# Value products near the diagonal for 8 queries at a time, and no padding of TensorE's program

**Profiler page.** The page is one execution under the profiler, slowest core; times in us unless marked ns, Lnnn a source line. Parts: engine busy times, 40 slices in busy tenths (PEclk is TensorE's granted clock), DMA queues, the critical chain, the costliest instruction groups (busy, mean ns, idle before and its releaser), DMA issues. The chain is left out here.

```text
span 1522.0 us, 75140 instructions
## 1 busy us (share of the span) xinstructions
PE 1325.6 (87%) x32698; PEld 895.9 (59%) x32698; DVE 1111.2 (73%) x2461; ACT 797.9 (52%) x1408; POOL 541.3 (36%) x552
## 2 busy tenths in 40 slices
PE   2785399999999999988989899999999999999887
PEld 1352256666666666655668565666666666666555
DVE  7684378888888888887764676777777767777762
ACT  1332135655665666655541455665666555656544
POOL 3453212222222222222434244444444444444423
PEclk9897559999999999999995799999999999999999
DMA  4444546666556555554564566666666666666532
GB/s 97 138 142 138 159 158 200 200 207 193 186 183 191 190 176 183 181 184 153 174 189 145 160 183 182 183 192 198 186 183 196 183 176 180 190 183 183 149 104 58
DMA packets 167209, 260.10 MB, mean 171 GB/s; under 512 B 33980, under 2 KB 89397, under 8 KB 166886
## 3 DMA queue, kind: packets, MB, share of 16 engines
q1 hardware_dynamic: 155414, 248.46, 52.5%
q0 software_dynamic: 11472, 6.83, 3.7%
HBM read 145.14 MB, written 112.37 MB: 169 GB/s over the span
## 5 line engine op out<-in xcount | busy, mean ns | idle before, releaser
L1408 DVE TRANSPOSE_TENSOR_REDUCE tops<-PS 128x16 f32<-128x512 f32 x1024 | 689.7, 699 | 190.1 <-PE PS L697 183.9
L1096 ACT ACTIVATE PT<-PS 128x512 f32<-128x512 f32 x1024 | 590.2, 596 | 423.4 <-PE PS L697 416.1
L697 PE MATMUL PS<-Qs,Ks 73*32 73x512 bf16 (+29 forms) x11904 | 666.4, 322 | 66.8 <-DVE tops L1408 45.6
L697 PEld LDWEIGHTS PS<-Qs,Ks 73*32 73x32 bf16 (+1 forms) x11904 | 308.9, 97 | 266.7 <-DVE tops L1408 94.0
L697 PE MATMUL PS<-PT,Vst 128*9 128x256 f32 (+7 forms) x7552 | 345.4, 286 | 12.6 <-issue 12.1
L638 POOL COPY WP<-PT 128x768 f32<-128x768 f32 x128 | 105.3, 822 | 645.4 <-ACT PT L1096 460.9
L697 PE MATMUL PS<-WT,eye 96*32 96x96 bf16 (+2 forms) x4352 | 294.7, 206 | 0.2 <-issue 0.2
L697 PEld LDWEIGHTS PS<-PT,Vst 128*9 128x9 f32 x7552 | 187.8, 91 | 82.6 <-issue 32.3
L697 PEld LDWEIGHTS PS<-WT,eye 96*32 96x32 bf16 x4352 | 186.8, 99 | 22.5 <-issue 1.2
L657 POOL TENSOR_TENSOR ajp<-dq_s,ajp 128x508 bf16<-128x508 f32 x128 | 147.3, 1151 | 10.4
L626 POOL DMA_INDIRECT acc_d<-XNA,tok_i x64 | 100.8, 1575 | 78.8 <-DMA acc_d<-XNA,tok_i 66.2
(11 more groups left out here) (199 smaller groups left out, 1025.9 us busy)
## 6 DMA issues: line engine op xcount, KB each, us to landing
aj_d<-ajp SPq DMA_DIRECT2D x64, 768.0 KB
WT<-aj_d SPq DMA_DIRECT2D x192, 256.0 KB
dq_d<-dq_e SPq DMA_DIRECT2D x64, 512.0 KB, 5.3
dq_s<-dq_d SPq DMA_DIRECT2D x64, 512.0 KB, 3.9
TOE<-toe_d SPq DMA_DIRECT2D x33, 768.0 KB, 5.8
q_stack<-PT SPq DMA_DIRECT2D x24, 256.0 KB, 2.5
Qs<-q_stack SPq DMA_DIRECT2D x64, 96.0 KB
Ks<-k_stack SPq DMA_DIRECT2D x64, 96.0 KB
```

The costliest lines, as they stand in the source:

```text
L697: return pe.matmul(o, l, r, start=start, stop=stop, skip_group_check=True)
L1096: act.activation(PT[:, TILE + N * J + 512 * half:TILE + N * J + 512 * half + 512], PS[:, 2 + u % 2, :], ACT.Exp).then_inc(s2_read, 1)
L1408: dve.tensor_reduce(tops[:, (h + 1) % 2, s // 2, 16 * (s % 2):16 * (s % 2) + 16], PS[:, s % 2, :].rearrange("p (c i) -> p c i", i=TILE), A ...
```

**Timings so far.**

| | before |
|---|---|
| time, median of 3 runs | 1525.88 us (1518.67, 1525.88, 1528.88) |
| span of the profiled execution | 1522.0 us |
| TensorE matmuls busy | 1325.6 us (87%) |
| VectorE busy | 1111.2 us (73%) |
| ScalarE busy | 797.9 us (52%) |
| GpSimd busy | 541.3 us (36%) |
| instruction fetches (queue q8) | 264 packets, 4.33 MB |
| DMA, all queues | 260.10 MB, mean 171 GB/s |

**Task.**

```python
idx = clip(j - i, -31, 31) + 31                 # 63 buckets, one for each pair of query i and key j
attn = q @ k.T + take(q @ rpe_k_table, idx) + take(k * scale @ rpe_q_table, idx).T
attn = softmax(attn)
out = attn @ v
S = segment_sum(attn over j, by idx)            # N x 63 for each query
out = out + einsum("inbh,hnd->bhid", S, rpe_v_table)
```

**Patch.**

`near` makes the products for 8 queries at a time in two column groups of 64 instead of 4 queries in four groups of 32: 16 inner products and 8 at the edges, where 32 and 16 were. The moving operand and the output have 64 columns (56 at the edges) instead of 32 (28), and the stationary operand has 64 columns instead of 32. The edge products now alternate between the two groups; before, 8 went to one group and then 8 to another. The masked tile `Ym` is 512 columns instead of 256. The four products that add it read a strided 256 of them each. All `pause` calls are gone. On SyncE the store of `dq_e` to `dq_d` stands ahead of the store of `ajp` to `aj_d` instead of at the end of the iteration.

```diff
-        Ym = sb("Ym", [P, 256])
-        ysel = sb("ysel", [P, 4, HD])
-        ymask = sb("ymask", [P, 4])
+        Ym = sb("Ym", [P, 512])
+        ysel = sb("ysel", [P, 2, HD])
+        ymask = sb("ymask", [P, 8])
@@ SyncE, iteration
+                if on(4):
+                    sp.wait_ge(dq_copied, h + 5)
+                    wait(sp, dq_in, 16 * (h + 4))
+                    sp.dma_start(dq_d[:, 64:64 + N], dq_e[:, :]).then_inc(dq_out, 16)
                 if on(3):
                     t = h + 3
                     sp.wait_ge(aj_parts, 2 * t + 2)
...
                     load_w2(sp, 0)
-                if on(4):
-                    sp.wait_ge(dq_copied, h + 5)
-                    wait(sp, dq_in, 16 * (h + 4))
-                    sp.dma_start(dq_d[:, 64:64 + N], dq_e[:, :]).then_inc(dq_out, 16)
@@ TensorE
-            def pause(count):
-
-                for _ in range(count):
-                    pe.sem_inc(paced, 1)
-
             pe.sem_inc(fin_psum, 1)
-            pause(START)
@@ TensorE, near
-                for b, k in [(8 + 8 * q + a, 0) for a in range(8) for q in range(4)] + [(b, -1) for b in range(8)] + [(b, 1) for b in range(40, 48)]:
-                    to = (b - 8) % 32
-                    q, a = to // 8, to % 8
+                for b, k in [(4 + 8 * g + a, 0) for a in range(8) for g in range(2)] + [(b, k) for a in range(4) for b, k in ((a, -1), (20 + a, 1))]:
+                    g, a = divmod((b - 4) % 16, 8)
                     J0, J1 = max(0, -k), min(NJ, NJ - k)
-                    ins = mm(PS[TILE * q:TILE * q + TILE, 6, 32 * a + 4 * (J0 + k):32 * a + 4 * (J1 + k)],
-                             TOE[:, SPAN - 4 * b - 4:SPAN - 4 * b, :].rearrange("p a b -> p (a b)"), WP[:, J0:J1, 4 * b:4 * b + 4],
+                    ins = mm(PS[64 * g:64 * g + 64, 6, 64 * a + 8 * (J0 + k):64 * a + 8 * (J1 + k)],
+                             TOE[:, SPAN - 8 * b - 8:SPAN - 8 * b, :].rearrange("p a b -> p (a b)"), WP[:, J0:J1, 8 * b:8 * b + 8],
                              start=k == 0 and a == 0)
@@ TensorE, slot 15
-                            ins = mm(PS[TILE * q:TILE * q + HD, 4 + (c - 1) % 2, 0:256], ysel[:, q, :], Ym[:, :], start=False)
+                            ins = mm(PS[TILE * q:TILE * q + HD, 4 + (c - 1) % 2, 0:256], ysel[:, q // 2, :],
+                                     Ym[:, :].rearrange("p (t n) -> p t n", t=NJ)[:, :, TILE * (q % 2):TILE * (q % 2) + TILE], start=False)
@@ TensorE, end of each slot
-                    if s == 11 and h in (-4, -3, -2):
-                        pause(RAMP)
-                    if s >= 12 and h >= 0:
-                        spare = BLOCK - PER_HEAD - (EXTRA if j_r == 2 else EXTRA + 1 if h == LISTS else 0)
-                        pause(spare // 4 + (s - 12 < spare % 4))
@@ TensorE, expert stage
-                pause(9)
@@ VectorE, slot 13
-                        dve.tensor_tensor(Ym[:, :].rearrange("p (t a x) -> p a t x", t=NJ, x=4),
-                                          PS[:, 6, 0:256].rearrange("p (a t x) -> p a t x", t=NJ, x=4),
-                                          ymask[:, :].unsqueeze(1).unsqueeze(1).broadcast_to([P, 8, NJ, 4]),
+                        dve.tensor_tensor(Ym[:, :].rearrange("p (t a x) -> p a t x", t=NJ, x=8),
+                                          PS[:, 6, :].rearrange("p (a t x) -> p a t x", t=NJ, x=8),
+                                          ymask[:, :].unsqueeze(1).unsqueeze(1).broadcast_to([P, 8, NJ, 8]),
                                           ALU.mult).then_inc(ym_ready, 1)
```

More of the change, by code:

```diff
@@ L49 @@
 SLOTS = 16
[L50 to L54, removed]
 LAG = 6
@@ L314, in program @@
         xb_in = [sem(f"xb_in{k}") for k in range(SETS)]
-        rel_done, paced = sem("rel_done"), sem("paced")
+        rel_done = sem("rel_done")
         y_added = sem("y_added")
@@ L1281, in _ @@
             dve.memset(exb[:, :, :], 0.0).then_inc(exb_zeroed, 1)
-            dve.tensor_reduce(ysel[:, :, :], ident[:, :].rearrange("p (q x d) -> p q d x", q=4, x=4), AX.X, ALU.add)
-            for x in range(4):
-                dve.tensor_reduce(ymask[:, 3 - x:4 - x], ident[:, :].rearrange("p (q x d) -> p x q d", q=4, x=4)[:, x, :, :],
+            dve.tensor_reduce(ysel[:, :, :], ident[:, :].rearrange("p (g x d) -> p g d x", g=2, x=8), AX.X, ALU.add)
+            for x in range(8):
+                dve.tensor_reduce(ymask[:, 7 - x:8 - x], ident[:, :].rearrange("p (g x d) -> p x g d", g=2, x=8)[:, x, :, :],
                                   AX.XY, ALU.add)
```

**After the run.** The edit cost 0.71% of the run time.

| | before | after |
|---|---|---|
| time, median of 19 runs of each in one comparison | 1525.79 us (1513.36 to 1534.62) | 1538.34 us (1523.74 to 1553.86) |
| ratio, 95% interval | | 1.0071 (1.0042 to 1.0100) |
| span of the profiled execution | 1522.0 us | 1534.9 us |
| mean granted clock of TensorE (1 is 2.4 GHz) | 0.937 | 0.923 |

A forecast was written before the change was run, and what follows sets the result against it. TensorE was taken to bound the kernel, with the distance products' store and load beside it in later heads. Near products 35, padding 6, store 12, less 5 for VectorE and 5 for fetches: 43 us, so 1483 us, range 1440 to 1525.

The forecast's parts named there:

- What bounds the kernel: TensorE, with a DMA chain beside it: While heads run: 185 us of matmuls in every 200 us; later heads' store and slanted load cost TensorE 39.3 us waiting.
- Store first, 12 us gained: Later heads: the store ahead of 768 KB of bias parts lands about 1 us earlier, giving back some 12 of 39.3 us.
- Near products, 0.55 us a head, 35 us: Near products in each head: 48 records instead of 96, two groups side by side, save 35 us over 64 heads.
- The rule that the burst goes by its records, about 19 ns each: Near products: 96 records took 1.98 us a head, so time follows their number; 48 records would need 0.9 us.
- Padding, 6 us gained for the increments, 5 us lost for the fetches: Every head: 17 small instructions fewer save perhaps 0.1 us; program no longer aligned to heads is sometimes fetched at worse moments.
- The strongest way to the other side: Near products and fetches: 64-column groups don't overlap, 2.5 us against 1.8, and bad fetches stall TensorE: 1585 us; slower had 0.11.
- VectorE, 5 us lost: Mask of twice the columns: about 0.3 us more, 5 us where VectorE's maxima hold TensorE up.
- the columns of the estimate (1.2 us): New near products: streaming 8 x 64 and 4 x 56 columns at 1.7 ns each takes 1.2 us if both groups overlap.

**Why the prediction was wrong.**

The prediction said 1483 us, 2.8% faster; it was 1538.34 us, 0.7% slower. The main cause is the order of the two stores: with it put back, and the rest of the change kept, the kernel took 1509.58 us, 0.990 of before. So the near products and the missing padding together gave 1%, where the prediction had 35 + 6 - 5 - 5 = 31 us or 2%, and the store order cost 1.7%, where it had a gain of 0.8%.

Some words for what follows. `dq_e` are the distance products of a head: SyncE stores them (512 KB) to `dq_d` and loads them back at a slant as `dq_s`, for which TensorE waits. `ajp` are 768 KB of bias parts on the same queue, and every second head loads the tile `TOE` (768 KB) as well. TensorE's program is loaded in blocks of 256 instructions, 16.4 KB each; a boundary wait is idle time of TensorE at the first instruction of a block, for want of the block. All sums of waits are over the same two stretches of each profiled run, 1115 us in which heads run.

- **What bounds the kernel: TensorE, with a DMA chain beside it.** That held. What was left out is that TensorE also waits for its own program, and works at half clock behind gaps. In the heads of before that was 16.1 us of boundary waits and 10.2 us at half clock.
- **Store first, 12 us gained: the step that made the kernel slower.** The wrong sign. The reasoning was that 512 KB which stand ahead of 768 KB land sooner. The store did: it landed a median of 2.7 us after its issue, instead of 5.3 us. But what TensorE waits for is the load behind it, and in the heads in which TensorE waits this now stands behind both `ajp` and `TOE`. The pile of bytes ahead of it is the same, and it starts later: `ajp` was issued 0.88 us before the end of `dq_e`, and now 0.47 us behind it, as SyncE waits for `dq_e` first. So `dq_s` landed 10.8 us after the end of `dq_e` instead of 9.7 us in heads with a `TOE` load. In the other heads it came 0.5 us sooner, but there TensorE had waited for it in 5 of 28 only. The waits for `dq_s` are 25.0 us, against 16.5 us with the old order. The other part of the cost is program: boundary waits are 25.2 against 15.2 us. The traffic has moved from ahead of the near products to behind them: from 3 to 5 us after their start the DMA engines' share is 0.94, against 0.60 with the old order, and TensorE's next blocks are fetched in that time. With the new store order alone in the kernel before, the boundary waits rose from 16.1 to 35.8 us in the same way, TensorE came later to `dq_s` and waited 11.3 instead of 17.9 us for it, and the kernel lost 0.5% in all.
- **Near products, 0.55 us a head, 35 us.** Mis-sized, and by the first step of the sum: the 1.98 us that stood for a burst held a boundary wait of 0.23 us, and the usual burst was 1.66 us. The new one is 1.61 us: 0.05 us a head, 3 us. The rule that the burst goes by its records, about 19 ns each, failed with it: half the records took as long. What the smaller number of instructions did bring is program: with the padding gone in both, boundary waits went from 76.5 us to 15.2 us with the new near products (old store order), and the time from 1.0586 to 0.9902 of before.
- **Padding, 6 us gained for the increments, 5 us lost for the fetches.** The term for the fetches was far too small for what the padding did. With the padding alone taken out of the kernel before, it took 1611.46 us against 1528.34 us, 5.9% slower by the ratio of that comparison. Its purpose was the place of the boundaries. With all instructions of all heads kept and only their numbering shifted by 140, the kernel took 1737.11 us, 14% slower. That shows the place as the cause, as the increments were all still there. In the change most of this cost did not come due, because the new near products went with it; the prediction had not foreseen that either.
- **The strongest way to the other side.** It put 45 us on groups of 64 columns that don't overlap, and 32 us on fetches at bad moments, half a microsecond a head. The first did not come: the burst took 1.61 us, and not 2.5. The second names a cause that is real. With the old near products the missing padding cost 1.3 us a head (83 us over 64); in the whole change boundary waits grew by 9.1 us only, from 16.1 us.
- **VectorE, 5 us lost.** The mask grew from 425 to 692 ns, 17.1 us in all. TensorE's waits for the maxima in the heads did not grow (38.9 us before, 38.2 us after), so it cost next to nothing.
- **The clock was no term at all.** In the heads of after TensorE spent 81.9 us at half clock, with the order put back 41.0 us. Four transposes took 1.11 us there and 0.62 us at full clock, so 41 us more at half clock cost at most an estimated 41 x (1 - 0.62/1.11) = 18 us. With 18.5 us more of the two waits this is some 37 us, an estimate from above for these stretches, beside the 25.5 us by which the two profiled spans differ.

How the two things behind a boundary wait fit together: the trace shows loads of 16.4 KB, 256 instructions, and each wait at the first instruction of a block. In the shifted kernel the fetch that was waited for in one head began 2.4 us behind the crossing of the boundary before, with the DMA engines full meanwhile, and in all its 63 boundary waits TensorE went on 2.2 to 2.8 us behind the start of the fetch. A block that holds most of the old near products was used up in 2.8 us, against 5.5 us elsewhere in the head. With the new ones the blocks that end 128 to 511 instructions behind their start last 4.4 to 4.7 us (medians of those without a wait). The stores have just filled the engines then. The Trainium skill, in "Advanced Engine Details and Errata", section "ISA Cache", gives a line of 16 KB or 256 instructions and says that there are only two lines. The size agrees with the packets of this trace; the number of lines no run here shows.

What stays open: what the near products are worth by themselves where the boundaries are aligned, and how the 1% of the kernel with the order put back is shared between them and the increments that are gone. Against the kernel before it has no fewer waits worth the name (31.7 us of both kinds against 34.0) and more time at half clock, and still is 14.1 us faster. That the traffic delays the fetch is argued from its start in the traces (with the new store order alone it moved from 2.3 to 3.1 us behind the boundary before); no run took the traffic away.

**What to carry to other kernels.**

A program written out in full is a stream of data as well. Where TensorE is busy nearly all the time, as here with 185 of every 200 us, look at idle times of TensorE that "issue" ends, count instructions, and see whether they stand at multiples of a block. If they do, the place of the boundaries relative to bursts of short instructions and to large transfers can be worth more than the instructions themselves. Change the length of an iteration only together with a look at where the boundaries go, and read the length of a burst from several heads. Putting an urgent transfer first on a queue helps only if nothing that could have started earlier has to wait for it: ask what lands last, when the whole pile begins, and what else is fetched while it moves.

**What was unexpected in the hardware.**

- A shift of the program by 140 instructions, with no other change, cost 14% (1737.11 against 1523.72 us).
- Increments of a semaphore in TensorE's program follow each other every 0.15 us; 28 in a row held TensorE idle for 3.35 us.
- Two groups of 64 columns side by side, 48 records, took 1.61 us; four groups of 32, 96 records, took 1.66 us. The burst went neither by the number of records nor by the columns of the estimate (1.2 us).
- After gaps of TensorE of some 0.8 to 2.3 us the granted clock fell to 1.2 GHz in some heads and not in others: 3 times in the heads of before, with 16 gaps of over 0.7 us, and 14 times in after, with 35. One of the 14 came behind no gap of over 0.4 us.
- The store order, which leaves TensorE's program as it is, more than doubled its waits for its program in the kernel before, from 16.1 to 35.8 us.
